# Values of two small attentions kept in SBUF, and the router's loads and products issued with the projections'

**Profiler page.** The page is one execution under the profiler, slowest core; times in us unless marked ns, Lnnn a source line. Parts: engine busy times, 40 slices in busy tenths (PEclk is TensorE's granted clock), DMA queues, the critical chain, the costliest instruction groups (busy, mean ns, idle before and its releaser), DMA issues. The chain is left out here.

```text
span 2484.4 us, 40089 instructions
## 1 busy us (share of the span) xinstructions
PE 2002.1 (81%) x11262; PEld 1229.1 (49%) x11265; DVE 1641.9 (66%) x3280; ACT 1211.0 (49%) x2569; POOL 855.4 (34%) x705
## 2 busy tenths in 40 slices
PE   6799998569999999999823444999988459999898
PEld 3367776236666666666611222444436224443676
DVE  6889998435555555555488754676738257775798
ACT  1055554336666666666611120566654216666554
POOL 0257675136666566666600030000004300000465
PEclk9899999779999999999956775899999659999999
DMA  1066663620000000000000034011104421110565
GB/s 38 4 148 150 147 144 78 223 93 29 30 28 30 20 28 30 28 21 29 18 9 0 0 119 120 23 38 28 42 10 93 173 50 43 28 38 22 124 140 115
DMA packets 84373, 157.10 MB, mean 63 GB/s; under 512 B 11904, under 2 KB 49696, under 8 KB 76880
## 3 DMA queue, kind: packets, MB, share of 16 engines
q1 hardware_dynamic: 83584, 155.47, 24.4%
q10 hardware_dynamic: 720, 0.79, 0.1%
HBM read 116.04 MB, written 39.98 MB: 63 GB/s over the span
## 5 line engine op out<-in xcount | busy, mean ns | idle before, releaser
L1647 ACT ACTIVATE a_e_sb<-a_ps 128x512 f32<-128x512 f32 (+3 forms) x1168 | 532.1, 493 | 468.1 <-PE a_ps L1537 244.2
L1719 DVE TENSOR_REDUCE a_neg_max_sb<-a_pm 128x1 f32<-128x512 f32 (+3 forms) x1152 | 574.6, 550 | 125.2 <-PE a_pm L1498 69.8
L1453 POOL TENSOR_TENSOR a_e_lo_sb<-a_e_sb,a_e_hi_sb 128x512 fp32r<-128x512 f32 (+3 forms) x384 | 383.6, 1006 | 275.8 <-ACT a_e_hi_sb L1636 273.0
L1534 PE MATMUL a_ps<-a_q_sb,a_k_sb 97*128 97x512 bf16 (+11 forms) x1536 | 460.0, 346 | 5.9 <-ACT a_e_sb L1647 5.4
L1496 PE MATMUL a_pm<-a_k_sb,a_q_sb 96*128 96x512 bf16 (+7 forms) x1152 | 381.0, 365 | 34.4 <-DMA a_k_sb<-a_k_parts 21.7
L978 POOL TENSOR_TENSOR e_hidden_sb<-e_prod_sb,e_share_sb 128x512 f32<-128x512 f32 x224 | 336.8, 1521 | 159.6 <-DVE e_prod_sb L942 133.3
L1534 PEld LDWEIGHTS a_ps<-a_q_sb,a_k_sb 97*128 97x128 bf16 (+2 forms) x1536 | 204.7, 144 | 164.9 <-ACT a_e_sb L1647 111.3
L951 DVE TENSOR_TENSOR e_hid_lo_sb<-e_hidden_sb,e_hid_hi_sb 128x512 fp32r<-128x512 f32 x224 | 268.0, 1199 | 0.2
L970 POOL MEMSET e_hidden_sb<- 128x1 f32 x3 | 0.3, 101 | 770.1 <-POOLq L73 770.1
L904 ACT ACTIVATE e_silu_sb<-e_pg 128x512 f32<-128x512 f32 x224 | 134.0, 598 | 199.7 <-PE e_pu L834 199.6
L1496 PEld LDWEIGHTS a_pm<-a_k_sb,a_q_sb 96*128 96x128 bf16 (+1 forms) x1152 | 148.2, 132 | 122.1 <-DVE a_neg_max_sb L1719 63.2
(11 more groups left out here) (301 smaller groups left out, 3381.2 us busy)
## 6 DMA issues: line engine op xcount, KB each, us to landing
e_share_sb<-e_shares SPq DMA_DIRECT2D x112, 512.0 KB, 6.2
a_v_rows<-a_v_hi_sb SPq DMA_DIRECT2D x2, 4160.0 KB, 18.3
a_v_low_rows<-a_v_lo_sb SPq DMA_DIRECT2D x2, 4160.0 KB, 27.4
a_vv_sb<-a_v_rows SPq DMA_DIRECT2D x32, 260.0 KB, 2.7
a_vlo_sb<-a_v_low_rows SPq DMA_DIRECT2D x32, 260.0 KB, 2.9
a_v_rows<-a_v_sb SPq DMA_DIRECT2D x2, 4096.0 KB, 12.6
a_vv_sb<-a_v_rows SPq DMA_DIRECT2D x16, 512.0 KB
e_gu_sb<-in_e_w SPq DMA_DIRECT2D x56, 128.0 KB, 5.3
```

The source lines that it names most:

```text
L1453: nc.gpsimd.tensor_tensor(e_lo[n % E_RING][:, lo:], e[n % E_RING][:, 0, lo:], e_hi[n % E_RING][:, lo:].bitcast(F32), ALU.subtract).then_in ...
L1534: ins = nc.tensor.matmul(bank[:, lo - first:], k[b][0:terms[m], m, g, t * P:(t + 1) * P], q[b][0:terms[m], m, half, g, lo - first:], start ...
L1647: nc.scalar.activation(e[st % E_RING][:, g, lo:], ps[n % RING][:, lo:], ACT.Exp, scale=scale).then_inc(exp_done, 1)
L1719: nc.vector.tensor_reduce(out=dst, in_=bank[:, 0:hi], op=ALU.max, axis=AX.X, negate=True).then_inc(trial_read, 1)
```

**Timings so far.**

- median of 3 runs: 2489.17 us (2481.92 to 2489.42)
- profiled execution, own time: 2486.15 us
- its span: 2484.4 us
- TensorE busy: 2002.1 us, 81%
- VectorE busy: 1641.9 us, 66%
- ScalarE busy: 1211.0 us, 49%
- GpSimd busy: 855.4 us, 34%
- mean granted TensorE clock: 0.906
- store of values in layers 2 and 3: 2 of 4,096 KB, median 12.6 us to landing
- load of values in their units: 16 of 512 KB
- GpSimd's zero fill of the values' padding: 128x5888 in 5.01 us, once for each of the two layers

**Reference program.**

```python
Q, K, V = (heads(W_Q), heads(W_K), heads(W_V))          # 16 heads of width 8
scores = jnp.einsum('bhqd,bhkd->bhqk', Q, K) / D_HEAD ** 0.5
probs = jax.nn.softmax(scores + causal, axis=-1)
out = jnp.einsum('bhqk,bhkd->bhqd', probs, V)
out.transpose(0, 2, 1, 3).reshape(B, S, D_MODEL) @ W_o
...
logits = xt @ router_w.T + routing_bias
probs = jax.nn.sigmoid(logits)
topk_p, topk_idx = jax.lax.top_k(probs, TOP_K)
topk_p = topk_p / jnp.sum(topk_p, axis=-1, keepdims=True)
w = jnp.zeros((T, E)).at[jnp.arange(T)[:, None], topk_idx].add(topk_p)
```

**Change tried.** In layers 2 and 3 the values, 9 columns for each head, stay in an SBUF tensor that outlives the projection stage; their store and the units' loads are gone. For each unit GpSimd copies four heads' values into one of two padded buffers, whose padding it fills once. The router is cut in three: its three loads are issued behind the projections' loads, its products for the logits stand between the products for queries and keys and those for the values, and the rest stays behind the projections'. In layer 3 the units no longer wait for the end of the weighing on the DMA-issuing engine; in layer 2 they still do, for the null values' loads. In the diff the router's part that is only indented is left out.

```diff
-def route_top2(c, s, block, tag, softmax, copies, rows):
+def route_top2(c, s, tag, softmax, copies, rows):
...
-    @block.sync
-    def _(sp):
+    def load(sp):
         sp.dma_start(w[:, :], c.dram[f"{tag}_w"]).then_inc(loaded, 16)
         sp.dma_start(bias[:, :], c.dram[f"{tag}_b"].to_broadcast([P, E])).then_inc(loaded, 16)
         sp.dma_start(lower[:, :, :], c.dram["lower"].to_broadcast([P, E, E])).then_inc(loaded, 16)
...
-    @block.tensor
-    def _(pe):
+
+    def logits(pe):
         pe.wait_ge(loaded, 48)
         for t in range(TILES):
             ins = nc.tensor.matmul(pl[:, t, :], c.xnT[:, t * P:(t + 1) * P], w[:, :], start=True, stop=True)
         ins.then_inc(logits_ready, 1)
...
+    def add(block):
+        @block.sync
+        def _(sp):
+            sp.wait_ge(rows_ready, GROUPS)
+            parts = [(slice(g * GRP, (g + 1) * GRP), shares[32 * g:32 * g + E, :]) for g in range(GROUPS)]
+            store_rows(sp, c, rows, parts, E, copies, 2 * copies if copies == 1 else copies, stored)
+
+        @block.tensor
+        def _(pe):
...
+    return load, logits, add
...
@@ -1004,8 +1015,8 @@
         if self.small:
             self.q = nc.dram_tensor(f"{tag}_q_parts", (HEADS, self.rows, BATCH, SEQ), self.moved, kind="Internal").ap()
             self.k = nc.dram_tensor(f"{tag}_k_parts", (HEADS, self.rows, BATCH, self.keys), self.moved, kind="Internal").ap()
-        self.v = nc.dram_tensor(f"{tag}_v_rows", (P, HEADS, TILES, self.out_rows), F32, kind="Internal").ap()
         if not self.small:
+            self.v = nc.dram_tensor(f"{tag}_v_rows", (P, HEADS, TILES, self.out_rows), F32, kind="Internal").ap()
             self.v_lo = nc.dram_tensor(f"{tag}_v_low_rows", (P, HEADS, TILES, self.out_rows), F32, kind="Internal").ap()
 
     def hold(self, s):
@@ -1016,7 +1027,10 @@
         self.k_sb = [s.sb(f"{tag}_k{i}", [P, terms, G, SEQ + 32 * self.null], self.part) for i in range(2)]
         self.v_null_sb = [s.sb(f"{tag}_vn{i}", [P, G, self.out_rows]) for i in range(2)] if self.null else None
         self.zero = s.sb(f"{tag}_zero", [P, 1])
-        self.mixed = s.sb(f"{tag}_mixed", [P, TILES, HEADS, self.width]) if self.small else None
+        if self.small:
+            self.mixed = s.sb(f"{tag}_mixed", [P, TILES, HEADS, self.width])
+            self.v_all = s.sb(f"{tag}_v", [P, HEADS, TILES, self.width + 1])
+            self.v_sb = [s.sb(f"{tag}_vv{i}", [P, G, SEQ // P, self.out_rows]) for i in range(2)]
         self.filled = s.sem(f"{tag}_filled")
 
     def fill(self, nc, pool):
@@ -1032,6 +1046,8 @@
                 fills += [(words(q[:, 0, :, :, :]), 0.0), (words(k[0:96, 0, :, :]), 0.0), (k[96:97, 0, :, 0:self.keys], 1.0)]
             else:
                 fills += [(words(q[W:96, 1, :, :, :]), 0.0), (words(k[W:96, 1, :, :]), 0.0), (words(k[W:W + 1, 1, :, :]), 1.0)]
+            if self.small:
+                fills += [(self.v_sb[b][:, :, :, W + 1:], 0.0)]
             if self.null:
                 fills += [(k[96:97, 0, :, self.keys:], 0.0), (self.v_null_sb[b][:, :, :], 0.0)]
         for n, (rows, value) in enumerate(fills):
@@ -1052,7 +1068,7 @@
         full = {n: s.sb(f"{tag}_{n}_full", [P, BATCH, SEQ if n == "q" else h.keys]) for n in "qk"}
         rest = {n: s.sb(f"{tag}_{n}_rest", list(full[n].shape)) for n in "qk"}
         part = {n: [s.sb(f"{tag}_{n}_part{i}", list(full[n].shape), BF16) for i in range(3)] for n in "qk"}
-        v = s.sb(f"{tag}_v", [P, HEADS, TILES, h.out_rows])
+        v = h.v_all
         pq = [s.ps(f"{tag}_pq{i}", [P, GRP]) for i in range(2)]
         pt = [s.ps(f"{tag}_pt{i}", [P, GRP]) for i in range(2)] if rope else None
         VR = 2 if rope else 4
@@ -1062,6 +1078,7 @@
         v_done, v_copied, v_filled = s.sem(f"{tag}_v_done"), s.sem(f"{tag}_v_copied"), s.sem(f"{tag}_v_filled")
         hi_done, rest_done, mid_done, lo_done = (s.sem(f"{tag}_{n}") for n in ("hi", "rest", "mid", "lo"))
         stored = s.sem(f"{tag}_stored")
+        load_route, route_logits, add_route = route(s)
         block = s.block()
         per = SEQ // GRP
         order = [("q", g) for g in range(GROUPS)] + [("k", g) for g in range(GROUPS)]
@@ -1076,6 +1093,7 @@
                 for b in range(BATCH):
                     with nc.allow_non_contiguous_dma(reason="the null key is a column"):
                         sp.dma_start(full["k"][:, b, SEQ:SEQ + 1], c.dram[f"{tag}_k_null"]).then_inc(loaded, 16)
+            load_route(sp)
             n = 0
             for i, (name, parts, rows) in enumerate((("q", Q_PARTS, h.q), ("k", K_PARTS, h.k))):
                 for sem, p in ((hi_done, HI), (mid_done, MID), (lo_done, LO)):
@@ -1086,14 +1104,10 @@
                                 dst = rows[:, k * h.width:(k + 1) * h.width, b, :]
                                 sp.dma_start(dst, part[name][p][:, b, :]).then_inc(stored, 16)
                                 n += 16
-            sp.wait_ge(v_copied, TILES)
-            sp.wait_ge(v_filled, 2)
-            sp.dma_start(h.v, v[:, :, :, :]).then_inc(stored, 16)
-            sp.wait_ge(stored, n + 16)
+            sp.wait_ge(stored, n)
 
         @block.gpsimd
         def _(pool):
-            nc.gpsimd.memset(v[:, :, :, h.width + 1:], 0.0).then_inc(v_filled, 1)
             nc.gpsimd.memset(v[:, :, :, h.width:h.width + 1], 1.0).then_inc(v_filled, 1)
             h.fill(nc, pool)
 
@@ -1107,6 +1121,7 @@
                 if rope:
                     nc.tensor.matmul(pt[i % 2][:, :], w[f"w{name}_turn"][:, :], cols, start=True, stop=True)
                 nc.tensor.matmul(pq[i % 2][:, :], w[f"w{name}"][:, :], cols, start=True, stop=True).then_inc(projected, 1)
+            route_logits(pe)
             for t in range(TILES):
                 if t >= VR:
                     pe.wait_ge(v_copied, t - VR + 1)
@@ -1155,7 +1170,7 @@
                 nc.scalar.activation(v[:, :, t, 0:h.width], pv[t % VR][:, :].rearrange("p (a d) -> p a d", d=h.width),
                                      ACT.Copy).then_inc(v_copied, 1)
 
-        route(s, block)
+        add_route(block)
 
 
 def stage_project_v(c, h, w_v):
@@ -1270,7 +1285,7 @@
     with c.scope() as s:
         w = None if h.small else s.sb(f"{tag}_w", [P, 4 * W])
         q, k, v_null = h.q_sb, h.k_sb, h.v_null_sb
-        v = [s.sb(f"{tag}_vv{i}", [P, G, KT, h.out_rows], F32 if h.small else F32R) for i in range(2)]
+        v = h.v_sb if h.small else [s.sb(f"{tag}_vv{i}", [P, G, KT, h.out_rows], F32R) for i in range(2)]
         e = [s.sb(f"{tag}_e{i}", [P, G, GRP]) for i in range(E_RING)]
         if not h.small:
             v_lo = [s.sb(f"{tag}_vlo{i}", [P, G, KT, h.out_rows], F32R) for i in range(2)]
@@ -1295,6 +1310,7 @@
         consts_in, masks_ready = s.sem(f"{tag}_consts"), s.sem(f"{tag}_masks")
         qk_in = [[s.sem(f"{tag}_qk_in{b}{g}") for g in range(G)] for b in range(2)]
         v_in = [s.sem(f"{tag}_v_in{b}") for b in range(2)]
+        v_placed = [s.sem(f"{tag}_v_placed{b}") for b in range(2)]
         w_in, hi_done, k_doubled, e_rounded, e_split = (s.sem(f"{tag}_{n}") for n in (
             "w_in", "hi_done", "k_doubled", "e_rounded", "e_split"))
 
@@ -1391,9 +1407,8 @@
                 sp.dma_start(w[:, :], w_qk[bass.ds(i, 1), :, :].rearrange("a d n -> (a d) n")).then_inc(w_in, 16)
 
             def load_v(i, b):
-                for dst, src in ((v, h.v),) if h.small else ((v, h.v), (v_lo, h.v_lo)):
-                    dst = dst[b][:, :, :, :] if h.small else dst[b][:, :, :, :].bitcast(F32)
-                    sp.dma_start(dst, src[:, bass.ds(i * G, G), b * KT:(b + 1) * KT, :]).then_inc(v_in[b], 16)
+                for dst, src in () if h.small else ((v, h.v), (v_lo, h.v_lo)):
+                    sp.dma_start(dst[b][:, :, :, :].bitcast(F32), src[:, bass.ds(i * G, G), b * KT:(b + 1) * KT, :]).then_inc(v_in[b], 16)
                 if h.null:
                     for g in range(G):
                         sp.dma_start(v_null[b][32 * g:32 * g + 1, g, :],
@@ -1418,8 +1433,9 @@
                     if h.small:
                         sp.wait_ge(scored, NSLOT * (u + 1))
                         load_qk(i + 1, b)
-                    sp.wait_ge(weighed, E_RING + NS * (u + 1))
-                    load_v(i + 1, b)
+                    if h.null or not h.small:
+                        sp.wait_ge(weighed, E_RING + NS * (u + 1))
+                        load_v(i + 1, b)
 
             if not h.small:
                 load_w(0)
@@ -1435,7 +1451,7 @@
                     unit(i, b, False)
             for b in range(2):
                 unit(last, b, True)
-        QK_LOADS, V_LOADS = 32, 16 * (1 + G * h.null if h.small else 2)
+        QK_LOADS, V_LOADS = 32, 16 * (G * h.null if h.small else 2)
 
         @block.gpsimd
         def _(pool):
@@ -1461,7 +1477,17 @@
                     if after and trials_by(n) >= NPR > (trials_by(n - 1) if n else 0):
                         double_k(*after)
 
-            if not h.small:
+            def place_v(i, b):
```

(68 more changed lines are left out.)

**After the run.** Run time went down by 2.4%.

| | before | changed |
|---|---|---|
| median | 2488.62 us (2481.92 to 2489.42, 4 runs) | 2425.97 us (2422.14 to 2430.93, 4 runs) |
| ratio | | 0.976, 95% interval 0.974 to 0.978 |
| profiled execution, own time | 2486.15 us | 2430.93 us |
| its span | 2484.4 us | 2429.1 us |

The head of the changed kernel's page: busy time by engine and the traffic of the main memory. Apart from GpSimd, whose 16 copies of the values and smaller fills have taken the place of the large fills, the engines do the same work as before; 8.4 MB less are read and 8.4 MB less written (116.04 and 39.98 MB before).

What follows compares the result with a forecast made beforehand. The prediction took one serial chain, from the wait for the values' store through the router's loads, products and ranking, to set the projection stage's end. Savings of 33 + 28 + 0 = 61 us gave 2428 us from 2489, range 2414 to 2442.

Steps and rivals of the forecast that it cites:

- Layer 2, 33 us forecast: Layer 2's projection stage: with loads and products early, VectorE ranks right after the keys, ending at 1494.0, not 1527.2 us.
- the one wait that was put at nothing: Layer 2's ranking: ScalarE's exponential comes about 6 us into the chain, its value copies nearly done, and costs nothing more.
- Layer 3, 28 us forecast: Layer 3's projection stage: the ranking, waiting for ScalarE's sigmoid, starts near 1959.6 us instead of 1987.80, saving 28 us.
- The step that missed: Layer 3: the logits' products, now ahead of the values' products, push ScalarE's copies of the values back by about 1 us.
- The keys' stores: Layer 2's projection stage: issued by 1489.54 us, they land about when the shares are ready, without the values' 12.6 us queued.
- Attentions, 0 to 1 us forecast to be gained: Both attentions: GpSimd's copies take under 1 us each and nobody waited for the removed loads, so 0 to 1 us gained.
- a milder danger: Attentions: a lower granted clock as the idle time ahead of them shrinks; no size given, slower overall at 0.01.
- The strongest way to end slower: Attentions: GpSimd's copies outlast a 26 us unit, TensorE waits 5 us for each of 16, adding 80 us; slower at 0.01.

**Why the prediction was right.**

The prediction was 2428 us, and 2425.97 us were measured. **The main cause of the outcome** is that the router no longer runs as a serial chain behind the wait for the stores. With the router's loads and products alone moved forward the kernel took 2438.93 us, some 47 us less than before; with the values alone kept in SBUF it took 2467.96 us, 18 us less. The router's chain, not the traffic, held most of the time.

- **Layer 2, 33 us forecast, 32.2 us measured.** The step was that VectorE ranks as soon as it is through with the keys, 13.7 us to the store of the shares. In the changed kernel these take 1499.58 - 1485.05 = 14.5 us. The difference is the one wait that was put at nothing: VectorE stood 0.87 us for ScalarE's exponential, as ScalarE was held by the copies of the values until 1491.5 us and by a table load of 1.28 us behind them. That term was read rightly from the old trace, where ScalarE was free 1485.31 + 1.28 - 1480.27 = 6.3 us behind the end of the keys' split, in time for VectorE. It is 1491.49 + 1.28 - 1485.05 = 7.7 us now, since TensorE's products for the values, which the copies follow, took 8.33 us in place of 6.96 us.
- **Layer 3, 28 us forecast, 30.2 us measured.** The step that missed is that the router's products would push ScalarE's copies of the values back by about 1 us. Their old 7.00 us give that size: by the old trace the first products for the values would be over at 1945.1 + 7.0 = 1952.1 us, and ScalarE came to the copies at 1951.2 us. The router's products took 3.63 us where they stand now and were over at 1921.6 us, and the first products for the values at 1922.6 us, before ScalarE came to the copies at 1925.1. From the start of the keys' last split to the end of the table load it was 6.7 us in both kernels, and nothing was pushed back. The rest is about 1 us at the head and the tail of the stage. So the sum, 61 us forecast and 62.7 us measured by the medians, is this close in part by luck: the misses go both ways.
- **The keys' stores were to land about when the shares are ready.** They did: the wait for them was 3.1 us, and 2.2 us for the shares were left behind it.
- **Attentions, 0 to 1 us forecast to be gained.** They were 0.7 and 0.8 us longer, 322.3 and 296.7 us. That is as small as what stages that the change doesn't touch differ by from trace to trace (78.5 to 80.2 us for output, experts and norm), and no run here gives it a cause. In layer 3 it is not the copies: with the router alone moved, and the values still loaded, that attention took 296.7 us too. The loads that went had cost nothing that shows (321.4 and 297.0 us with the values alone kept in SBUF), and TensorE waited for none of the copies, 0.456 us each on an engine that did nothing else there. The lower clock that was named as a milder danger did not come: the granted clock in both attentions was 0.94 before and after.
- **The strongest way to end slower** was a GpSimd copy longer than a unit. It was priced with a unit of 26 us, from a window of 209 us taken for the whole attention. The attention lasts 322 us and a unit 40 us, so a copy has even more room; 0.456 us is about a ninetieth of it. The Trainium skill, "GPSIMD Engine Reference", section 3.1, gives about 1.8 cycles at 1.2 GHz for an element as the best case, in a tight loop. An estimate from that is 432 ns for 288 columns; the trace comes near it, with a median of 456 ns, although in 12 of the 16 copies the address comes from a register and the runs are of nine.

The place of the products in TensorE's order counts by itself: with the loads early but the products behind those for the values, the kernel took 2440.58 us, 14.6 us more than the changed kernel.

The router's three loads needed nothing that the values' store made, and still stood 11.9 us behind the wait for it on the issuing engine. The Trainium skill, "DMA: Bandwidth & Descriptors", section "Anatomy of one DMA — SWDGE (gpsimd) path", says that DMA engines do not wait on semaphores and that such waits happen on the issuing sequencer before dispatch. That section is on transfers issued by GpSimd; the trace agrees for these, which SyncE issues.

**What to carry to other kernels.**

Where independent work is appended to a stage, look at what its first load stands behind on the issuing engine: a wait for a store's landing makes the whole of it serial. Move the load and the first product forward to where the result is ready before it is wanted, and work out each half of such a change by the wait that then ends last: here halves of 20.6 us and 47.8 us overlapped by 6 us. Taking traffic away from a stage whose transfers nobody waits for gave nothing, as in the attentions.

**What the runs showed of the hardware.**

The router's same 32 products in layer 2 took 7.00 us behind an idle stretch of 21.5 us and 3.63 us right behind the projections. The windows of these products, before and then changed (length, busy times, granted clock behind the five engines):

```profile
1506.40:1513.40 7.00, 6.96 (x32) 6.90 (x32) 0.00 (x0) 0.00 (x0) 0.00 (x0) 0.50 0.00 0
```

```profile
1473.60:1477.20 3.60, 3.60 (x34) 3.59 (x33) 3.43 (x5) 0.93 (x1) 0.00 (x0) 1.00 0.70 240
```

The granted clock was 0.50, the lower level of 1.2 GHz, and 1.00, the upper of 2.4 GHz. The Trainium skill, "TensorE: Matmul & The Clock Gate", section "What's actually happening", has the lower level as that of an idle array; the trace agrees with 0.50 behind the idle stretch.

Busy products just ahead were not enough by themselves. With the router's products behind those for the values, TensorE was busy for 8.07 of the 8.10 us ahead of them, at a granted clock of 0.50, and they ran at 0.50 too:

```profile
1475.30:1483.40 8.10, 8.07 (x28) 6.87 (x29) 2.27 (x2) 3.92 (x14) 0.00 (x0) 0.50 0.99 326
1483.40:1490.30 6.90, 6.89 (x34) 6.79 (x32) 0.00 (x0) 1.60 (x3) 0.00 (x0) 0.50 0.76 257
```

One thing stays open: the products for the values of layer 2, behind 8.6 us of idle time in each case, ran in 6.96 us at a mean clock of 0.75 in the kernel before,

```profile
1478.00:1485.00 7.00, 6.96 (x28) 5.16 (x28) 2.26 (x2) 3.73 (x14) 0.00 (x0) 0.75 0.98 316
```

and in 8.34 and 8.33 us at 0.50 with the values alone kept in SBUF and with the router's products behind. TensorE's order of work up to there is the same in all three. In the changed kernel, behind 5.0 us of idle time, they took 8.33 us at 0.50. What set the clock no run shows. In the changed kernel it cost the 0.87 us above, by estimate: 6.96 us would have freed ScalarE 1.4 us earlier.
